# Eight-expert stages: turning the gate coefficients and the bias sums in the head of the stage instead of behind its last block

### What does this kernel compute?

```python
def _L1_ffn_ref(x, rw1, rw2, w1, b1, w2, b2):      # T = 1024, D = 256, I = 1024, E = 8
    logits = _gelu(x @ rw1) @ rw2
    probs = jax.nn.softmax(logits, axis=-1)
    wgt, idx = jax.lax.top_k(probs, TOP_K)         # TOP_K = 2
    E = w1.shape[0]
    out = jnp.zeros_like(x)
    for e in range(E):
        Ye = _gelu(x @ w1[e] + b1[e]) @ w2[e] + b2[e]
        Ce = _gelu(b1[e]) @ w2[e] + b2[e]
        for k in range(TOP_K):
            mask = idx[..., k] == e
            active = jnp.any(mask).astype(x.dtype)
            term = jnp.where(mask[..., None], Ye, Ce)
            out = out + active * wgt[..., k:k + 1] * term
    return out
x = x + 0.5 * _L1_ffn_ref(_layernorm(x, axis=-1), L1_ffn_rw1, L1_ffn_rw2, L1_ffn_w1, L1_ffn_b1, L1_ffn_w2, L1_ffn_b2)
```

### What was edited?

TensorE turns the bias sums and the coefficients right behind the products of ones in the head, of which there are ten instead of 16, into PSUM banks 6 and 4, 5. ScalarE copies `coefT` behind the gelu of the first block, VectorE makes the addition that completes `cb` behind the halves of the first block, and the second product of the first block waits for it, since it writes bank 6. The bias products and their additions to X stay behind the last block.

```diff
--- before.py
+++ after.py
@@ -534,6 +534,14 @@
         half = CF // 2
         if not W["first_time"]:
             keep_awake(c, eng, 0, W["idle"])
+        if not gated:
+            W["bias_wait"](eng)
+            W["bias_turn"](eng)
+            eng.wait_ge(*s_cf(1))
+            for t in range(NT):
+                ins = eng.matmul(c.bank(4 + t // 4)[0:2 * E, (t % 4) * P:(t % 4 + 1) * P], coef[:, t, :], c.ident[:, :],
+                                 start=True, stop=True)
+            ins.then_inc(s_cft.sem, 1)
 
         def turn_x(b, p):
 
@@ -591,6 +599,8 @@
             else:
                 for ready in W["second_ready"]:
                     eng.wait_ge(*ready)
+                if not gated:
+                    eng.wait_ge(*W["bias_done"][0])
             w2h, w2l = W["second"]
             i = 0
             for q in range(2):
@@ -606,7 +616,6 @@
         if not gated:
 
             eng.wait_ge(*s_yi(1))
-            W["bias_wait"](eng)
         for ready in W["block_ready"]:
             eng.wait_ge(*ready)
         def step(b, p, first_use=False, x=True):
@@ -647,12 +656,6 @@
                 step_turned(b, b % 2, b % SLABS, x=(b < NB - 2))
         second(NB - 1, 0)
         if not gated:
-            eng.wait_ge(*s_cf(1))
-            for t in range(NT):
-                ins = eng.matmul(c.bank(2 + t // 4)[0:2 * E, (t % 4) * P:(t % 4 + 1) * P], coef[:, t, :], c.ident[:, :],
-                                 start=True, stop=True)
-            ins.then_inc(s_cft.sem, 1)
-            W["bias_turn"](eng)
             eng.wait_ge(*s_cfc(2))
             for ready in W["bias_done"]:
                 eng.wait_ge(*ready)
@@ -727,6 +730,9 @@
             block_h(NB - 1, 0)
         else:
             block_gelu(0, 0, 0, True)
+            eng.wait_ge(*s_cft(1))
+            for s in range(HALVES):
+                eng.activation(coefT[:, s * BANK:(s + 1) * BANK], c.bank(4 + s)[0:2 * E, :], ACT.Copy).then_inc(s_cfc.sem, 1)
             step_turned(0, 0, 0, True)
             step_turned(1, 1, 1)
             with eng.Fori(0, NB // 4 - 1) as i:
@@ -734,9 +740,6 @@
                     step_turned(4 * i + j, j % 2, j % SLABS)
             for b in range(NB - 5, NB - 1):
                 step_turned(b, b % 2, b % SLABS, x=(b < NB - 2))
-            eng.wait_ge(*s_cft(1))
-            for s in range(HALVES):
-                eng.activation(coefT[:, s * BANK:(s + 1) * BANK], c.bank(2 + s)[0:2 * E, :], ACT.Copy).then_inc(s_cfc.sem, 1)
 
 
     def dve(eng):
@@ -894,6 +897,7 @@
         else:
             half_h(0, 0, 0)
             half_h(0, 0, 1)
+            W["bias_add"](eng)
             step_turned(0, 0, y=False)
             step_turned(1, 1, True)
             step_turned(2, 0, True)
@@ -905,7 +909,6 @@
         block_y(NB - 1, 0)
 
         if not gated:
-            W["bias_add"](eng)
             for t in range(NT):
                 eng.wait_ge(*s_bt(t // 2 * 2 + 2))
                 eng.scalar_tensor_tensor(c.X[:, t, :], c.bank((0, 1, 4, 5)[t // 2])[:, t % 2 * D:(t % 2 + 1) * D], 0.5, c.X[:, t, :],
@@ -1051,7 +1054,7 @@
 
     def bias_turn(eng):
         for a in range(KD):
-            ins = eng.transpose(c.bank(7)[0:E1, a * P:(a + 1) * P], cbT[:, a, :], c.ident[:, :])
+            ins = eng.transpose(c.bank(6)[0:E1, a * P:(a + 1) * P], cbT[:, a, :], c.ident[:, :])
         ins.then_inc(s_cr.sem, 1)
 
     def bias_dve(eng):
@@ -1061,10 +1064,10 @@
 
     def bias_add(eng):
         eng.wait_ge(*s_cr(1))
-        eng.tensor_tensor(cb[0:E1, :], c.bank(7)[0:E1, 0:D], b2s, ALU.add).then_inc(s_cb.sem, 1)
+        eng.tensor_tensor(cb[0:E1, :], c.bank(6)[0:E1, 0:D], b2s, ALU.add).then_inc(s_cb.sem, 1)
 
     stage_ = dict(sync=load_cb, act=bias_act, dve=bias_halves, load_w2=load_w2)
-    W = dict(r1h=rr_h, r1l=rr_l, r2=rw2, router_ready=[w1_split["done"](5), s_in(48)], second=(w2_h, w2_l), block_ready=[w2_split["done"](w2_split["count"])], second_ready=[], cb=cb, first_time=False, idle=16,
+    W = dict(r1h=rr_h, r1l=rr_l, r2=rw2, router_ready=[w1_split["done"](5), s_in(48)], second=(w2_h, w2_l), block_ready=[w2_split["done"](w2_split["count"])], second_ready=[], cb=cb, first_time=False, idle=10,
              slabs=slabs, slab_rows=A["w1_rows"], slab_ready=[s_rows(16 * 5)],
              bias_part=bias_part, bias_wait=bias_wait, bias_dve=bias_dve, bias_turn=bias_turn, bias_add=bias_add, bias_done=[s_cb(1), s_cbin(16)])
     return stage_, W
```

### Where does the old version spend its time?

How to read it: one execution, slowest core, us unless ns; L and a number is a source line. 1 busy time by engine, 2 the same in 40 slices (tenths; PEclk the granted TensorE clock), 3 DMA queues, 4 the chain that set the end, 5 groups by cost and what they waited for, 6 DMA issues and landing times.

```text
span 958.1 us, 20839 instructions
## 1 busy us (share of the span) xinstructions
PE 827.1 (86%) x7586; PEld 542.1 (57%) x7587; DVE 604.4 (63%) x1085; ACT 419.7 (44%) x942; POOL 354.5 (37%) x463
## 2 busy tenths in 40 slices
PE   3399978888887799988899999897899977999994
PEld 2156644233333356654699998444344534999993
DVE  4756655989953446646555564688877645656555
ACT  5445534266774344434344443465111162554440
POOL 2412134005311312123544552424987633455530
PEclk9999999999998899988899999799999998999997
DMA  8325555122125224422876661200000014766634
GB/s 292 116 82 179 174 166 177 38 67 79 53 101 189 89 95 129 150 64 94 325 254 246 236 224 75 89 1 1 0 1 0 1 45 160 254 227 232 249 135 143
DMA packets 45908, 125.34 MB, mean 131 GB/s; under 512 B 10201, under 2 KB 23466, under 8 KB 39822
## 3 DMA queue, kind: packets, MB, share of 16 engines
q0 software_dynamic: 13872, 69.54, 20.8%
q1 hardware_dynamic: 26038, 48.18, 15.3%
q10 hardware_dynamic: 5928, 6.65, 2.1%
HBM read 97.28 MB, written 26.71 MB: 129 GB/s over the span
## 4 chain that ended last, share of the span: by engine, by line
PE 63%; DVE 14%; ACT 7%; DMA 6%; issue 4%; POOL 4%; SPq 1%; ACTq 0%; DVEq 0%; POOLq 0%
PE psum L601 16%; PE psum L571 12%; PE psum L557 9%; PE psum L1413 3%; PE psum L1950 3%; DVE mem L1550 2%; PE psum L114 2%; DMA mem<-xn_dram,mem 2%; PE psum L1983 2%; PE psum L544 2%; PE psum L582 1%; PE psum L1385 1%; PE psum L1359 1%; DMA stage<-in_w 1%; ACT mem L181 1%
## 5 line engine op out<-in xcount | busy, mean ns | idle before, releaser
L601 PE MATMUL psum<-mem 128*128 x1536 | 178.8, 273 | 3.8 <-DVE mem L846 2.6
L601 PEld LDWEIGHTS psum<-mem 128*128 128x128 f16 x1536 | 146.5, 98 | 23.8 <-issue 4.8
L958 POOL DMA_INDIRECT y_dram<-mem x64 | 66.0, 1031 | 187.6 <-DVE mem L862 187.6
L571 PE MATMUL psum<-mem 128*128 128x128 f16 x2208 | 132.4, 220 | 0.0
L694 ACT ACTIVATE mem<-psum,mem 128x128 f32<-128x128 f32 x368 | 104.9, 368 | 57.0 <-PE psum L571 55.4
L571 PEld LDWEIGHTS psum<-mem 128*128 128x128 f16 x2208 | 128.4, 99 | 0.7
L953 POOL DMA_INDIRECT mem<-xn_dram,mem x64 | 67.0, 1046 | 102.3 <-PE psum L544 79.8
L1498 ACT ACTIVATE mem<-psum 128x512 f32<-128x512 f32 (+1 forms) x160 | 80.0, 552 | 52.0 <-PE psum L1393 34.5
L557 PE MATMUL psum<-mem 128*128 x432 | 100.5, 391 | 0.7 <-issue 0.7
L853 DVE CAST mem<-mem 128x512 f16<-128x512 f32 x92 | 45.9, 499 | 79.0 <-ACT mem L694 77.8
L1550 DVE TENSOR_REDUCE mem<-psum 128x2 f32<-128x1024 f32 (+2 forms) x96 | 87.0, 944 | 11.3 <-PE psum L1359 6.8
(11 more groups left out here) (261 smaller groups left out, 1326.6 us busy)
## 6 DMA issues: line engine op xcount, KB each, us to landing
stage<-in_w SPq DMA_DIRECT2D x32, 512.0 KB, 3.8
w_rows<-mem SPq DMA_DIRECT2D x8, 1024.0 KB, 8.8
xn_dram<-mem ACTq DMA_DIRECT2D x32, 128.0 KB, 1.8
mem<-y_dram SPq DMA_DIRECT2D x16, 256.0 KB, 5.5
mem<-in_w_gate SPq DMA_DIRECT2D x4, 512.0 KB, 6.5
mem<-in_w_up SPq DMA_DIRECT2D x4, 512.0 KB, 10.2
mem<-in_w_down SPq DMA_DIRECT2D x4, 512.0 KB, 13.6
mem<-y_dram SPq DMA_DIRECT2D x16, 128.0 KB, 2.4
```

Source lines behind the costliest of these rows:

```text
L571: ins = eng.matmul(c.bank(2 * p + j // half)[:, j % half * P:(j % half + 1) * P], mats[q][:, l, k, j * P:(j + 1) * P], x[:, p, k, :], star ...
L601: ins = eng.matmul(c.bank(6)[:, 0:D], a[:, 0 if gated else p, q * half + j, :], w[:, at], start=(i == 0), stop=(i == 3 * CF - 1))
L958: eng.indirect_dma_start(c.y_dram[:, :], bass.IndirectOffsetOnAxis(ap=yidx[:, b:b + 1], axis=0), yo[:, b % 2, :], None).then_inc(s_ys[b % ...
```

### What were the times without the change?

| what | value |
|---|---|
| median of 3 runs | 954.51 us (953.34 to 955.45) |
| profiled execution | 959.95 us, span 958.1 us |
| TensorE busy | 827.1 us (86%) |
| VectorE busy | 604.4 us (63%) |
| ScalarE busy | 419.7 us (44%) |
| GpSimd busy | 354.5 us (37%) |

### Faster or slower?

The edit hardly moved the run time (-0.47%).

The kernel after took 953.5 us (median of 20 runs, 948.98 to 959.29) against 956.88 us of the kernel before, timed beside it (20 runs, 952.76 to 963.73): a ratio of 0.9953, 95% interval 0.9935 to 0.9971, so 4.5 us less (2.8 to 6.2). The ratio and its interval are estimated over all the runs; the two medians as they stand lie 3.4 us apart, inside the interval. The profiled execution took 955.4 us, its span 953.6 us.

A forecast was written before the change was run, and what follows sets the result against it. Once turns and copies leave the end of each eight-expert stage, loads of the scattered rows were to be the last wait. Terms -2.0 - 3.2 + 0.9 + 0.5 + 0.2 = -3.6 us gave 951.0 us, range 947.5 to 955.0.

The forecast's parts named there:

- Turns and copies taken off the path: Behind each stage's last block: bias products start at once, take about 3.5 us at full clock; scattered-row loads become the last wait.
- Size of the two ends: From last block to combine: gain of about 3.2 us in the first eight-expert stage, 2.0 us in the second.
- First load of the second stage: End of second stage: loads issued at 942.90 land 5.5 us later in the median; last tiles limit combine, starting about 946.5.
- Heads: Stage heads: turns added, six of 16 warming products (2.5 us) removed; net cost +0.9 us first stage, +0.5 us second.
- First block: First block of the stage: +0.2 us waiting for the bias addition; ScalarE's copies (1.1 us) and the addition fit idle time.
- The strongest way to the other side: Heads: clock not raised, turns and first blocks at half speed, some 4 us lost each, time near 957.5 us; slower 0.12.

### Why was the prediction right, and where its terms missed?

The forecast was 3.6 us less, 951.0 us counted from 954.51; timed side by side the kernel before took 956.88 us and the kernel after 953.5, a ratio of 0.9953 (0.9935 to 0.9971), 4.5 us less; a second measurement gave 0.9969 (0.9946 to 0.9993). The main cause is that the turns of the coefficients and the wait for ScalarE's copies no longer stand behind the last block of the two eight-expert stages. With them there, the combine (the adding of the experts' outputs to X) began 10.2 to 12.6 us after the start of the last second product, in every execution of that order; with them in the head of the stage it began 8.7 to 9.0 us after it, and where the bias products and additions were left out altogether it was still 8.8 us. So the scattered rows' way to DRAM and back is the last wait now.

- **Turns and copies taken off the path.** Expected: the products start at once, run at full clock in about 3.5 us, and the loads become the last wait. The products started at once and the loads became the last wait: in the profiled execution the products took 3.7 us, and VectorE then idled for 1.65 and 1.75 us until a load landed. The full clock was not assured, though: in a second execution of the same kernel the clock fell 2.5 us behind the last dense product, and the bias products of the first stage took 4.69 us. It cost nothing there, as the load landed 0.62 us later still.
- **Size of the two ends.** Expected 3.2 us less in the first stage (its own figures, 602 against 605.59, would have made it 3.6) and 2.0 us less in the second. The first pair of profiles, one of each kernel, gave 3.66 us (12.55 to 8.89) and 1.86 us (21.21 to 19.35, to the end of the span). But the first figure was read from an execution in which the clock fell early. A second profile of the same kernel had 10.24 and 21.37 us; with the means of two executions of each kernel the ends gave 2.5 and 1.9 us. That the sum of the forecast lies so near the measurement is in part luck. The mechanism stood; the step that failed is taking the old length of the products, 6.03 us, as the price of their place. It is 3.72 us at full clock and up to 2.3 us more where the clock falls meanwhile; against the execution in which it stayed up, the first end gained 1.4 us (10.24 to 8.84).
- **First load of the second stage.** Expected: the combine begins near 946.5, which is 3.6 us behind the issue of the loads at 942.90, held by the last tiles. Measured: 2.99 us behind the issue, and then one more wait of 0.64 us at the fifth tile. I had folded both in one number; the end of the span came out within 0.2 us of it.
- **Heads** (first product of ones to first block), in which the turns are added and six ones go. Expected 0.9 and 0.5 us more. Measured 1.00 and 0.69 us more in the first pair, 1.1 and 0.7 us with the means of two executions. The six ones were put at 2.5 us, all at half clock; the run of ones shortened by 1.85 us (6.28 to 4.43) and 1.30 us (5.66 to 4.36), since the last of the 16 had already run at full clock. The clock rose during the turns in the first stage (0.50, then 0.69 in the next microsecond), and in the second while the ones still ran. The six ones taken out are what holds the cost down: with all 16 kept the heads took 9.96 and 9.32 us and no gain was left (ratio 0.9999, 0.9977 to 1.0021). Taken out alone, without the moves, they gained nothing (0.9995, 0.9971 to 1.0020).
- **First block.** Expected 0.2 us for its wait for the bias addition. From the first product of the first block to its second product it was 5.67 us against 5.58 us, 0.1 us. No further cost of ScalarE's two copies (1.05 us) and the addition (0.41 us) was found: from the first block to the last second product the first stage took 128.42 and 128.15 us with the change, and 128.06 us in the second execution of the kernel before.
- **The strongest way to the other side**, ten ones that leave the turns and the first block at half clock, did not come about: in all three profiled executions with ten ones and the turns behind them the first product of the first block took 2.84 us in both stages. It was a fair fear: with ten ones and no turns behind them it took 4.05 and 4.47 us. In the first stage the clock rose 5.7 us after the first product of ones with the turns, and 9.2 us after it without them; in the second it rose in both, and fell again without them. That it is the turns' work in place of a pause that makes this difference is inferred from these two orders and was not varied further.

The two heads and two ends add up to 3.8 us less in the first pair of profiles and to 2.6 us less in the means, from which 0.1 us for the first block is to be taken. The measured 4.5 us (2.8 to 6.2) and 3.0 us (0.7 to 5.2) are somewhat above the means; the medians lay 3.4 and 2.6 us apart. Part of the rest stands in the blocks of the first stage: in the first execution of the kernel before they took 130.57 us, against 128.06 in its second, as TensorE waited 3.10 us for the gather of the fourth block, whose products then took 4.47 us instead of 2.84 (in the second execution it waited 1.27 and 0.70 us for two gathers):

```profile
479.45 0.43 PE L544 MATMUL psum<-ident,mem 128*128 128x128 f32 x2 [3.10 <-DMA mem<-xn_dram,mem]
479.72 4.47 PE L571 MATMUL psum<-mem 128*128 128x128 f16 x48
```

With the blocks counted the means come to 3.6 us less, but a wait that one of two executions of the same kernel shows is chance and no gain of the change. What fills the remainder was not found. The stretch from the combine of the first eight-expert stage to the head of the second, where nothing changed, took 194.1 to 199.1 us in the eight profiled executions, whatever the kernel, and the way to the first head varied by up to 3.7 us; two executions of each kernel can't tell the rest from chance.

### What carries over to other kernels?

Before you move work away from the end of a stage, find the wait that will end last without it, here the scatter and the loads, and price the move down to that wait and no further. Where TensorE does thin work (few rows, as in the bias products) or idles at the end of a dense stretch, its time there differs between executions of the same code, so take the price from several profiles, or from the length at full clock and at half clock as the two bounds. When products are moved to where TensorE used to be kept busy with ones, let them replace the ones: here moving alone gave nothing, cutting alone gave nothing, and both together 3 to 4.5 us.

### What did the runs show of the hardware?

The same 16 instructions of 16 rows by 256 columns, eight f32 bias products, took 3.7 to 6.0 us. The difference is the granted clock, which fell from 1.00 to 0.50 (2.4 to 1.2 GHz) behind the last dense products of 128 rows. In the kernel after this came 2.5 us after the last dense product in one execution, with TensorE working through the bias products without a pause, and 4.4 us after it in another stage; in the old order, with turns and a wait between, it came 4.2 us after it in one execution and 6.9 us in another. The Trainium skill, "TensorE: Matmul & The Clock Gate", What's actually happening, says of the rise at a kernel's start that it is run-variable, the same kernel showing different numbers of slow matmuls. The start was not read here, but the rise in the second head agrees: the same ten ones took 4.36 us in one execution of the kernel after and 4.01 us in the other. The runs show the same of the fall: the kernel before had 6.03 us in one execution and 3.72 us in the next.

Four products of ones in the idle wait did not keep the clock up: it fell 3.1 and 2.3 us after the last of them.

The last block's rows (128 KB) took 2.41 us from the scatter's issue to landing, and the first of eight loads of 256 KB 2.89 us, while the fifth landed 5.45 us after its own issue. The Trainium skill, "DMA: Bandwidth & Descriptors", Anatomy of one DMA, gives a fixed cost of about 2.0 us plus the bytes over 436 GB/s for a DMA that GpSimd issues; by that page an estimate for these 128 KB is 2.3 us, and the trace agrees with its 2.41 us. No engine works in these 2.41 and 2.89 us of the chain, and with the bias products and additions left out the combine began at most 0.2 us earlier: the floor of this end did not move with the engines' work.
